# Causal attention: q and k spread over the heads, and the reciprocal sums, by ScalarE from PSUM

### What does this kernel compute?

```python
# B, S, D = 16, 128, 128; H = 16 heads of hd = 8; x is normalised first
q = (x @ Wq.T).reshape(B, S, H, hd).transpose(0, 2, 1, 3)
k = (x @ Wk.T).reshape(B, S, H, hd).transpose(0, 2, 1, 3)
v = (x @ Wv.T).reshape(B, S, H, hd).transpose(0, 2, 1, 3)
scores = einsum('bhcd,bhsd->bhcs', q, k) / sqrt(hd)    # causal mask
out = einsum('bhcs,bhsd->bhcd', softmax(scores), v)
return out.reshape(B, S, D) @ Wo.T
```

### What was edited?

ScalarE gets a `masked` of its own. It reads q and k straight from PSUM bank `M[0]` and writes the four copies of each with a per-partition scale of 0 or 1, half of them (k) in odd units and half (q) in even units, behind `shift_row`. The plain copy to `qk` stays. The sums in `OB` are turned into reciprocals by ScalarE as exp(-ln(x)), at the head of odd units. GpSimd's `masked` for this stage and VectorE's reciprocal are gone, and the waits that guard `M[0]` now look at `qkz`.

```diff
--- before.py
+++ after.py
@@ -542,7 +542,7 @@
                         f = (u + 5) // 2
                         if 0 <= f < B:
                             pe_until.wait_ge("d_xn", f + 1)
-                            pe_until.wait_ge("d_vz", f - 1)
+                            pe_until.wait_ge("d_qkz", 2 * (f - 1))
                             pe_until.wait_ge("d_xT", f)
                             transpose(M[0][:, 0:T], xn_all[:, f, :], ident[:, :]).then_inc(s_("d_T"), 1)
                         c = (u - 3) // 2
@@ -551,7 +551,7 @@
                         f = (u + 3) // 2
                         if 0 <= f < B:
                             pe_until.wait_ge("d_xT", min(f + 2, B))
-                            pe_until.wait_ge("d_qkT", f)
+                            pe_until.wait_ge("d_qkz", 2 * f)
                             put(M[0][:, T:2 * T], SQ["a1_q"], xcT[f % 2][:, 0, :])
                             put(M[0][:, 2 * T:3 * T], SQ["a1_k"], xcT[f % 2][:, 0, :])
                             put(M[0][:, 3 * T:4 * T], xcT[f % 2][:, 0, :], SQ["a1_v"]).then_inc(s_("d_v"), 1)
@@ -629,7 +629,7 @@
                     l_in(0)
                 if u == 28:
                     pe_until.wait_ge("l_lcT", 2)
-                    pe_until.wait_ge("d_vz", B)
+                    pe_until.wait_ge("d_qkz", 2 * B)
                     put(M[0][:, :], lcT[0][:, 0, :], lwq[:, :]).then_inc(s_("l_qk"), 1)
                     put(M[1][:, :], lcT[0][:, 0, :], lwkv[:, 0:INNER]).then_inc(s_("l_qk"), 1)
                 if u == 29:
@@ -860,8 +860,27 @@
                             .then_inc(s_("b_silu"), 1)
                 nc.scalar.preload_act_table_set("natural_log_exp_and_others")
 
+            def masked(f, i):
+
+                act_until.wait_ge("d_S", 2 * (f - 2) + 2)
+                act_until.wait_ge("d_ST", 2 * (f - 2) + 2)
+                if f < 2:
+                    act_until.wait_ge("x_ST", NU)
+                for g in range(GH):
+                    last = a(qkz[f % 2][:, i, g, :], M[0][:, (1 + i) * T:(2 + i) * T], ACT.Copy, scale=head_of[:, g:g + 1])
+                last.then_inc(s_("d_qkz"), 1)
+
+            def reciprocals(c):
+                act_until.wait_ge("d_pv", c + 1)
+                act_until.wait_ge("d_oT", c)
+                a(rden[:, :], OB[:, T:2 * T], ACT.Ln).then_inc(s_("d_rd"), 1)
+                act_until.wait_ge("d_rd", 2 * c + 1)
+                a(rden[:, :], rden[:, :], ACT.Exp, scale=-1.0).then_inc(s_("d_rd"), 1)
+
             def causal_attention():
                 for u in range(-5, NU + 4):
+                    if u % 2 and 0 <= (u - 3) // 2 < B:
+                        reciprocals((u - 3) // 2)
                     if 0 <= u < NU:
                         exps("d", u, "x_pv")
                     f = (u + 5) // 2
@@ -880,6 +899,9 @@
                         value_rows("d", f, M[0][:, 3 * T:4 * T], "x_pv")
                     if 0 <= u + 1 < NU:
                         shift_row("d", u + 1)
+                    f, i = (u + 3) // 2, u % 2
+                    if 0 <= f < B and u >= -3:
+                        masked(f, i)
                     first_latent(u)
 
             def l_exps(c, v):
@@ -1132,10 +1154,6 @@
                         f = (u + 8) // 2
                         if 0 <= f < B:
                             rstd("c_mom", "c_rs", f + 1, mom[:, f, 1:2], (rs[:, f, 0:1], rs[:, f, 1:2]))
-                        f = (u + 2) // 2
-                        if 0 <= f < B:
-                            pool_until.wait_ge("d_qkT", f + 1)
-                            masked("d", f, "x_ST")
                         c = (u - 4) // 2
                         if 0 <= c < B:
                             rstd("d_mom", "d_rs", c + 1, mom[:, c, 1:2], (rs[:, c, 0:1], rs[:, c, 1:2]),
@@ -1316,7 +1334,10 @@
 
             def quotient(ph, c):
                 dve_until.wait_ge(ph + "_pv", c + 1)
-                link(v.reciprocal(rden[:, :], OB[:, T:2 * T]))
+                if ph == "d":
+                    dve_until.wait_ge("d_rd", 2 * c + 2)
+                else:
+                    link(v.reciprocal(rden[:, :], OB[:, T:2 * T]))
                 dve_until.wait_ge(ph + "_wo", c - 1)
                 v.tensor_tensor(oT[c % 2][:, :], OB[:, 0:T], rden[:, :], ALU.mult).then_inc(s_(ph + "_oT"), 1)
```

### Where does the old version spend its time?

The page is one execution under the profiler, slowest core; times in us unless marked ns, Lnnn a source line. Parts: engine busy times, 40 slices in busy tenths (PEclk is TensorE's granted clock), DMA queues, the critical chain, the costliest instruction groups (busy, mean ns, idle before and its releaser), DMA issues.

```text
span 849.6 us, 21307 instructions
## 1 busy us (share of the span) xinstructions
PE 698.9 (82%) x8523; PEld 459.5 (54%) x8524; DVE 622.6 (73%) x1455; ACT 373.2 (44%) x723; POOL 366.6 (43%) x571
## 2 busy tenths in 40 slices
PE   3389999976999984258888898999989999999974
PEld 2245566544666662135555555666666666666663
DVE  5757899984899984646999866477777767767654
ACT  1236656521444443213333354555555555555530
POOL 6216667654444435475676432233322333332220
PEclk9999999996999996758999999999999999999995
DMA  8000000000000000000000000000000000000000
GB/s 279 23 1 2 3 2 2 3 2 1 2 2 2 2 2 1 0 1 2 3 2 2 3 2 2 1 5 4 5 4 4 4 4 4 5 4 5 4 7 7
DMA packets 8643, 8.82 MB, mean 10 GB/s; under 512 B 1185, under 2 KB 7265, under 8 KB 8418
## 3 DMA queue, kind: packets, MB, share of 16 engines
q1 hardware_dynamic: 8546, 7.47, 2.8%
HBM read 6.42 MB, written 1.05 MB: 9 GB/s over the span
## 4 chain that ended last, share of the span: by engine, by line
PE 57%; DVE 27%; issue 6%; POOL 5%; ACT 4%; DMA 0%; SPq 0%; ACTq 0%; POOLq 0%; DVEq 0%
PE sA L272 18%; PE M L272 15%; PE OB L272 11%; PE sB L272 7%; DVE mx L1375 4%; DVE big L1350 4%; DVE lmx L1484 2%; DVE mm_hl L1382 2%; DVE rden L1319 2%; PE M L616 2%; DVE fitr L1365 1%; ACT lrow L917 1%; DVE mm_hl L1383 1%; DVE xn_all L1234 1%; PE M L678 1%
## 5 line engine op out<-in xcount | busy, mean ns | idle before, releaser
L1375 DVE TENSOR_REDUCE mx<-sA 128x8 f32<-128x1024 f32 x64 | 78.1, 1221 | 35.0 <-PE sA L272 33.5
L823 ACT ACTIVATE probs<-sB 128x1024 f32<-128x1024 f32 x64 | 65.5, 1024 | 76.3 <-PE sB L272 76.3
L1156 POOL TENSOR_TENSOR big<-big,lr 128x512 f32<-128x512 f32 x48 | 48.7, 1042 | 87.6 <-ACT lr L924 87.6
L272 PE MATMUL sA<-zz,qk 32*128 32x512 f32 x256 | 78.3, 686 | 3.7 <-POOL zz L1079 3.7
L1017 POOL TENSOR_SCALAR rs<-mom 128x1 f32<-128x1 f32 (+1 forms) x100 | 19.5, 195 | 132.3 <-DVE mom L1231 125.0
L272 PE MATMUL sB<-zz,qk 32*128 32x512 f32 x256 | 76.3, 671 | 0.0
L1079 POOL TENSOR_TENSOR zz<-qk,head_sb 128x512 f32<-128x512 f32 x64 | 65.2, 1039 | 12.2 <-ACT qk L878 11.0
L272 PE MATMUL M<-lwkv,xcT 128*128 128x512 f32 x128 | 69.5, 625 | 0.0
L1021 POOL TENSOR_TENSOR rs<-rs,col_sb 128x1 f32<-128x1 f32 (+1 forms) x100 | 56.8, 568 | 8.3
L272 PE MATMUL OB<-probs,vz 128*32 128x128 f32 x1536 | 51.8, 276 | 4.9 <-DVE oT L1321 2.2
L1234 DVE TENSOR_SCALAR xn_all<-x_res,mom,rs 128x128 f32<-128x128 f32 x80 | 44.5, 579 | 14.8 <-POOL rs L1021 14.8
(11 more groups left out here) (278 smaller groups left out, 1789.2 us busy)
## 6 DMA issues: line engine op xcount, KB each, us to landing
x_res<-x_dram SPq DMA_DIRECT2D x4, 256.0 KB, 3.5
wide_sb<-wide_in_dram SPq DMA_DIRECT2D x1, 1024.0 KB, 5.8
out_dram<-x_res SPq DMA_DIRECT2D x16, 64.0 KB, 1.5
lwkv<-l_wkv_dram SPq DMA_DIRECT2D x1, 512.0 KB
sqx_sb<-sq_x_dram SPq DMA_DIRECT2D x1, 384.0 KB, 5.7
rope_sb<-rope_in_dram SPq DMA_DIRECT2D x1, 320.0 KB, 7.5
sqd_sb<-sq_d_dram SPq DMA_DIRECT2D x1, 256.0 KB
lwq<-l_wq_dram SPq DMA_DIRECT2D x1, 256.0 KB
```

The source lines that it names most:

```text
L272: return nc.tensor.matmul(dst, lhsT, rhs_, start=start, stop=stop, skip_group_check=True)
L823: a(half_of(probs[c % 3], u), sB[:, :].rearrange("p (h t) -> p h t", t=T), ACT.Exp, scale=SCALE)\
L1156: p.tensor_tensor(qkn[n % 2][:, k, :].rearrange("p (h e) -> p h e", e=LD), qkr[n % 2][:, k, :].rearrange("p (h e) -> p h e", e=LD), spanne ...
L1375: v.tensor_reduce(mx[hf][:, :], sA[:, :].rearrange("p (h t) -> p h t", t=T), AX.X, ALU.max)\
```

### What were the times without the change?

| | before |
|---|---|
| median of 3 runs | 859.91 us |
| profiled execution, its time | 851.4 us |
| span of its trace | 849.6 us |
| TensorE matmul busy | 698.9 us (82%) |
| VectorE busy | 622.6 us (73%) |
| ScalarE busy | 373.2 us (44%) |
| GpSimd busy | 366.6 us (43%) |
| causal stage | about 367 to 515 us of the span |
| 440 to 460 us: PE, DVE, ACT, POOL busy of 20 us | 17.08, 18.71, 7.40, 13.68 us |
| the chain that ended last, by engine | PE 57%, DVE 27%, issue 6%, POOL 5%, ACT 4% |

### What did the forecast say?

It took TensorE's in-order queue, waiting for ScalarE's q copies before the masks, as the bound. Steady batches +7.5 us, three early batches +4, the start giving back up to 3.6: about +8, so 868 us, range 859 to 877.

### What happened to the run time?

Change in run time: +2.6%.

The changed kernel takes 880.62 us (median of 4 runs, 876.44 to 883.88) against 858.68 us before (median of 4, 855.01 to 860.34): ratio 1.0259, 95% interval 1.0201 to 1.0316. It is slower by some 22 us. Every ratio here is that of the means of the fast executions (the same kernel also has slower ones), so it differs a little from the ratio of the medians. The profiled execution took 876.44 us; the two traces, this one and that of the kernel before (851.4 us), differ by 25.1 us.

What follows compares the result with a forecast made beforehand.

Steps and rivals of the forecast that it cites:

- the wait that was to make it: Causal attention: TensorE's next masks and scores wait for ScalarE's four q copies; +7.5 us in some 12 steady batches.
- the masks 0.62 us later in a steady batch: Steady causal-attention batches: behind four q copies at 0.24 us each, masks move from 443.70 to 444.32; +7.5 us over some 12.
- the turn, which was to come 0.78 us earlier: TensorE's turn of the maxima: without GpSimd's multiplies stretching VectorE's mm_hl writes, it moves from 443.52 to 442.74.
- The start: Stage's start: three early batches cost about 1.4 us each, +4; removing the one zz wait gives back up to 3.6 us.
- VectorE is not what the next wait is for: Causal attention: VectorE gains slack, but the next wait behind the masks is exp, xT's copy and the projections.
- The strongest way to the other side: Copies hide behind TensorE's remaining work, VectorE's load decides; half the 0.95 us reciprocal won in 16 batches, 852 us; faster 0.12.

### Why the direction was right and the size was wrong

The forecast was 868 us, in a range of 859 to 877, slower with a chance of 0.78. Measured were 880.6 us: the direction was right, and so was the wait that was to make it. What failed are terms of the sum: the delay of the masks was put too small, and the granted clock and the end of the stage were put at nothing. Of the 25.1 us between the two profiled executions, 13.4 are the wait in twelve steady batches, where 7.5 were put, and 7.7 the clock (6.2 in nine of these batches, 1.6 at the end of the stage), where none was.

- **The main cause.** ScalarE makes the four spread copies of q in its queue behind its copy of the turned maxima, and TensorE's next instructions, the causal masks and scores of the next batch, wait for them. In the trace the masks come 1.77 us after the turn instead of 0.18 us. With nothing changed but the order of these two pieces on ScalarE, the kernel took 851.8 us, a ratio of 0.9963 to the kernel before, where the change has 1.0259; a steady batch took 8.0 us instead of about 10.3 (nine in 72.07 and 92.75 us; 77.05 before the change).
- **Term "the masks 0.62 us later in a steady batch": mis-sized.** It was 1.03 us (masks at +4.04 us from the start of the maxima reduce, +3.01 before), and with the clock at 1.00 it came to 9.5 us over nine batches and 3.9 over the next three. Part is ScalarE's pace: the first of the four started 0.30 us behind the copy of the maxima, where 0.16 was put, and they followed each other at 0.26 us (1.14 for four, 0.365 for one), where 0.24 was put, so that the masks came 1.77 us after the turn instead of 1.58. Part is the turn, which was to come 0.78 us earlier and came 0.56 earlier: with its multiplies gone GpSimd reached the hidden layer's rescaling multiply sooner (1.15 us behind the reduce instead of 3.63), and this 0.83 us operation now lay beside VectorE's cast of the maxima, which took 0.75 us, where it takes 0.17 in most batches. The multiply ran from 451.98 to 452.81 and the cast from 452.09 to 452.84. The Trainium skill's page "SBUF — State Buffer" (section "SBUF: two separate sides") describes the port pair that VectorE and GpSimd share as an exclusive lock; the cast's end 0.03 us behind the multiply's fits that. With the copies of q moved ahead, the multiply began after the cast in the same place of the batch, and the cast took 0.17 us. No run took the multiply alone away.
- **Missed: the clock.** The forecast left the granted clock as it was. In the steady batches it fell to 0.52 in two stretches of 6.17 us and in two shorter ones, where the kernel before had 1.00. When TensorE ran matmuls whose results nobody reads during the same wait, the clock stayed at 1.00 and nine batches took 86.6 us instead of 92.8: 6.2 us, and 1.6 more at the end of the stage. With only the reciprocals given back to VectorE the wait stayed, and the clock fell as before (0.50 for 6.22 us). Each of these is one trace. The Trainium skill ("TensorE: Matmul & The Clock Gate", Part 1) has the clock set by how busy the engine has been recently, and these traces agree.
- **The start: undersized.** Three early batches were to cost 4 us and the start to give back up to 3.6, TensorE's wait for GpSimd's first spread copies. That wait was not removed: TensorE waited 2.70 us for ScalarE's first eight copies where it had waited 3.6 for GpSimd's, and before unit 0 (a unit is half a batch) the gain was 1.1 us. Units 0 to 5 cost 2.7 us: together +1.5 instead of about +0.4. The clock was low in both kernels in much of these units, and its share is not taken apart.
- **Missed: the end of the stage.** From unit 29 to 31, a batch's length at the end of the stage, the kernel took 14.13 us instead of 10.11. There ScalarE also carries the copies of the first latent products. From the timeline of the changed kernel:

```profile
521.97 0.24 PE L272 MATMUL M<-identb,mm_hl 128*64 128x128 bf16 x1
...
522.55 1.14 ACT L870 ACTIVATE zz<-M,head_sb 128x128 f32<-128x128 f32 x4
...
523.84 1.10 PE L272 MATMUL M<-lwq,xcT 128*128 128x512 f32 x2 [1.62 <-ACT zz L870]
...
526.89 0.31 ACT L876 ACTIVATE rden<-OB 128x128 f32<-128x128 f32 x1
...
527.63 0.29 DVE L1342 TENSOR_TENSOR oT<-OB,rden 128x128 f32<-128x128 f32 x1 [6.01 <-ACT rden L878]
...
527.98 0.49 PE L272 MATMUL OB<-sqd_sb,oT 128*128 128x128 f32 x2 [0.53 <-DVE oT L1342]
```

  TensorE has turned the maxima at 521.97 and then waits 1.62 us for the last copies of q before it may overwrite the bank; the Ln (526.89) stands behind the latent copies, so VectorE has waited 6.01 us for rden and TensorE 0.53 us more for oT. The 4.0 us come apart by four traces, in which this stretch took, at a clock of 1.00: 10.11 us before the change, 10.92 with the reciprocals alone on ScalarE, 11.77 with the copies alone, and 12.58 with both and the matmuls added to the steady batches only. So 0.8 us are the reciprocals' and 1.7 the copies'; the remaining 1.6 are the clock, which was 0.88 here in the changed kernel.
- **"VectorE is not what the next wait is for": right.** With the reciprocals alone moved, VectorE was busy 60.6 us instead of 71.8 in nine batches, which took 77.09 against 77.05 us. VectorE's waits for rden, 30.3 us in the trace up to 520 us, cost nothing that these runs show outside the end.
- **The strongest way to the other side,** that the copies hide behind work that TensorE still has, did not happen in the change; it happened with the copies of q ahead of the copy of the maxima, where they ran beside TensorE's sums. Half of the reciprocal was to be won with it; moved alone, the reciprocal won nothing.

Sum of the parts, in the profiled pair: 9.5 wait and 6.2 clock in nine batches, 3.9 wait in the next three, 4.0 at the end (1.6 of it the clock), 2.7 in units 0 to 5, less 1.1 ahead of them, is 25.2 us, against 25.1 us between the first reduces of the latent stage.

### What carries over to other kernels?

Moving work to an idle engine costs, as here, what its queue order costs: look for the instruction on the path that already waits for that engine, and put the new work ahead of it if its inputs are ready, not between it and what the bottleneck needs next. A row in which the moved work takes 1.14 us says little until one knows what stands behind it. And a wait put into TensorE's stream can cost more than itself, so forecast the granted clock as a term of its own.

### What did the hardware show that was not expected?

With the wait in every batch the granted clock fell to 0.52 for 6.17 us twice in nine batches, and for a shorter time in two more, though no wait of TensorE for the copies was longer than about 1.5 us there; before the change, and with matmuls added in the same wait, it stayed at 1.00. The clock also differs between executions where nothing was changed: the kernel before had a mean clock over its span of 0.907 to 0.948 in 19 executions, and these means don't order its times (853.5 us at 0.914, 859.5 us at 0.935), so only the same stretch in two traces tells what the clock cost.

Ln and Exp of 128x128 took 0.29 and 0.31 us on ScalarE, together less than VectorE's reciprocal of 0.95 us from PSUM, and still the move gained nothing.
